# Values times probabilities in two runs of eight heads instead of four runs of four heads, in two attentions

## The diff under test

`values`, `evac`, `turn` and `finish` work on a half of a batch, eight heads, instead of a quarter. One tensor O of two banks replaces the two separate banks: `values` fills both, `evac` copies both with one instruction, `turn` transposes four blocks in one go, and `finish` has one reciprocal, one multiplication (two in the second attention) and one addition for both. The ring of probability tiles Pr grows from 8 to 12 heads. `lparts`, used in the setup of the bias, moves into the memory of that ring.

```diff
@@ -149,7 +149,7 @@
     x, mean, rstd, stats = res["x"], res["mean"], res["rstd"], res["stats"]
     scale = 1.0 / math.sqrt(DH)
     CROW, MROW, KM = 3 * 3 * DH, 96, 96
-    NPART, BUF, NP = ATT_PARTS, ATT_BUF, 8
+    NPART, BUF, NP = ATT_PARTS, ATT_BUF, 12
     BAND = 160
     FIRST = 8
     K0Q, K1Q = S, (P if causal else S)
@@ -173,14 +173,13 @@
         probs = sc.sb("Pr", [P, NP, 2 * S])
         Pr = [probs[:, i] for i in range(NP)]
         FROM = S - BAND
-        osb = [sc.sb(f"osb{i}", [P, S]) for i in range(2)]
-        rc = [sc.sb(f"rc{i}", [P, TB, 4]) for i in range(2)]
-        prod = [sc.sb(f"prod{i}", [P, TB, 4, DH]) for i in range(2)]
+        osb = sc.sb("osb", [P, 2, S])
+        rc = [sc.sb(f"rc{i}", [P, 2, 4 * TB]) for i in range(2)]
+        prod = [sc.sb(f"prod{i}", [P, 2, TB, 4 * DH]) for i in range(2)]
         Sx = [sc.ps(f"Sx{i}", [P, 2 * S]) for i in range(2)]
         SA = [sc.ps(f"SA{i}", [P, 2 * S]) for i in range(2)]
         SB = sc.ps("SB", [P, 2 * S])
-        O = [sc.ps(f"O{i}", [P, 2 * S]) for i in range(2)]
-        OT = [O[i][:, S:2 * S] for i in range(2)]
+        O = sc.ps("O", [P, 2, 2 * S])
 
 
         TURN = sc.ps("TURN", [P, 2 * S])
@@ -399,15 +398,15 @@
                     nc.scalar.activation(parts[:, :, 0, :], qk32[:].rearrange("p (c q) -> p c q", c=2), ACT.Copy)\
                         .then_inc(s["first_part"], 1)
 
-                def evac(b, c):
-                    wait(act, s["pv_done"], 16 * b + 4 * c + 4)
-                    wait(act, s["ot_mm"], 4 * b + c - 1)
-                    nc.scalar.activation(osb[c % 2][:], O[c % 2][:, 0:S], ACT.Copy).then_inc(s["o_ev"], 1)
+                def evac(b, half):
+                    wait(act, s["pv_done"], 16 * b + 8 * half + 8)
+                    wait(act, s["ot_mm"], 2 * b + half)
+                    nc.scalar.activation(osb[:], O[:, :, 0:S], ACT.Copy).then_inc(s["o_ev"], 1)
 
                 def step(b, k, a, x_, m, c, p):
                     for j in range(8):
                         if c:
-                            at = 2 * j % NP
+                            at = (16 * b + 2 * j) % NP
                             wait(act, s["pv_done"], 16 * b + 2 * j + 2 - NP)
                             wait(act, s["sa_mm"] if causal else s["biased"], 8 * b + j + 1)
                             nc.scalar.activation(probs[:, at:at + 2, 0:K0Q], pair(SA[j % 2], K0Q), ACT.Exp)\
@@ -425,10 +424,10 @@
                         if causal and p and j == 4:
                             wait(act, s["yt_mm"], b)
                             nc.scalar.activation(yT[:], TURN[:, 0:S], ACT.Copy).then_inc(s["yt_ev"], 1)
-                        if c and j % 2 == 0 and j:
-                            evac(b, j // 2 - 1)
+                        if c and j == 4:
+                            evac(b, 0)
                         if p and j == 0:
-                            evac(b - 1, 3)
+                            evac(b - 1, 1)
                         if a and j == 0:
                             project(b + 3)
                         if a and j == 1:
@@ -499,24 +498,28 @@
                     part_norm(0, FIRST, part_stats(0), 1)
                 v.wait_ge(w_in, W_ALL)
 
-                def finish(b, k, c):
-                    wait(v, s["ot_mm"], 4 * b + c + 1)
-                    q = c % 2
-                    o4 = OT[q].rearrange("p (t h e) -> p t h e", t=TB, h=4)
-                    n = 3 * (4 * b + c)
-                    nc.vector.reciprocal(rc[q][:], o4[:, :, :, DH]).then_inc(s["cseq"], 1)
+                def finish(b, k, half):
+                    wait(v, s["ot_mm"], 2 * b + half + 1)
+                    o = O[:, :, S:2 * S].rearrange("p c (u e) -> p c u e", e=32)
+                    n = (3 if causal else 2) * (2 * b + half)
+                    nc.vector.reciprocal(rc[half][:], o[:, :, :, DH]).then_inc(s["cseq"], 1)
                     wait(v, s["cseq"], n + 1)
-                    for t in range(TB):
-                        dst = y[k % 2][:, t, 32 * c:32 * c + 32].rearrange("p (h e) -> p h e", h=4) if causal \
-                            else prod[q][:, t]
-                        nc.vector.tensor_tensor(dst, o4[:, t, :, 0:DH],
-                                                rc[q][:, t].unsqueeze(2).to_broadcast([P, 4, DH]),
-                                                ALU.mult).then_inc(s["cseq"], 1)
-                    if not causal:
-                        wait(v, s["cseq"], n + 3)
-                        xs = x[:, bass.ds(TB * b, TB), 32 * c:32 * c + 32]
-                        nc.vector.tensor_tensor(xs, xs, prod[q][:].rearrange("p t h e -> p t (h e)"),
-                                                ALU.add).then_inc(s["fin"], 1)
+                    if causal:
+                        for c in range(2):
+                            at = 64 * half + 32 * c
+                            nc.vector.tensor_tensor(
+                                y[k % 2][:, :, at:at + 32].rearrange("p t (h e) -> p t h e", h=4),
+                                o[:, c, :, 0:DH].rearrange("p (t h) e -> p t h e", t=TB),
+                                rc[half][:, c].rearrange("p (t h) -> p t h", t=TB).unsqueeze(3)
+                                .to_broadcast([P, TB, 4, DH]), ALU.mult).then_inc(s["cseq"], 1)
+                        return
+                    nc.vector.tensor_tensor(prod[half][:].rearrange("p c t (h e) -> p c (t h) e", h=4), o[:, :, :, 0:DH],
+                                            rc[half][:].unsqueeze(3).to_broadcast([P, 2, 4 * TB, DH]),
+                                            ALU.mult).then_inc(s["cseq"], 1)
+                    wait(v, s["cseq"], n + 2)
+                    xs = x[:, TB * b:TB * b + TB, 64 * half:64 * half + 64].rearrange("p t (c m) -> p t c m", c=2)
+                    nc.vector.tensor_tensor(xs, xs, prod[half][:].rearrange("p c t m -> p t c m"),
+                                            ALU.add).then_inc(s["fin"], 1)
 
                 def add_band(b, j):
                     v.wait_ge(s["sa_mm"], 8 * b + j + 1)
@@ -577,12 +580,12 @@
                                 ).then_inc(s["red_done"], 1)
                         if m and j == LATE - 1:
                             split_maxima(b + 1, (k + 1) % 2)
-                        if c and j % 2 == 1 and j > 1:
-                            finish(b, k, (j - 3) // 2)
+                        if c and j == 5:
+                            finish(b, k, 0)
                         if p and j == 1:
-                            finish(b - 1, k + 3, 3)
+                            finish(b - 1, k + 3, 1)
                             if not causal:
-                                wait(v, s["fin"], 4 * b)
+                                wait(v, s["fin"], 2 * b)
                                 for t in range(TB):
                                     nc.vector.bn_stats(stats[:, TB * (b - 1) + t, :], x[:, TB * (b - 1) + t, :])
                         if a and j == 5:
@@ -660,26 +663,27 @@
                                                     start=False, stop=(i == NPART - 1))
                     last.then_inc(s["sb_mm"], 1)
 
-                def values(b, k, c):
-
-                    wait(pe, s["o_ev"], 4 * b + c - 1)
-                    wait(pe, s["cseq"], 3 * (4 * b + c - 1))
-                    wait(pe, s["ea_done"], 8 * b + 2 * c + 2)
-                    wait(pe, s["eb_done"], 8 * b + 2 * c + 2)
-                    for i in range(4):
-                        h, r = 4 * c + i, 32 * i
-                        nc.tensor.matmul(O[c % 2][r:r + 32, 0:S], V[k][:, 0, h, :], Pr[h % NP][:, 0:S],
-                                         start=True, stop=False)
-                    for i in range(4):
-                        h, r = 4 * c + i, 32 * i
-                        nc.tensor.matmul(O[c % 2][r:r + 32, S - K1Q:S], V[k][:, 1, h, :],
-                                         Pr[h % NP][:, K0Q:K0Q + K1Q], start=False, stop=True)\
-                            .then_inc(s["pv_done"], 1)
-
-                def turn(b, c):
-                    wait(pe, s["o_ev"], 4 * b + c + 1)
-                    for t in range(TB):
-                        last = nc.tensor.transpose(OT[c % 2][:, t * P:t * P + P], osb[c % 2][:, t * P:t * P + P], ident[:])
+                def values(b, k, half):
+
+                    wait(pe, s["o_ev"], 2 * b + half)
+                    wait(pe, s["cseq"], (3 if causal else 2) * (2 * b + half))
+                    wait(pe, s["ea_done"], 8 * b + 4 * half + 4)
+                    wait(pe, s["eb_done"], 8 * b + 4 * half + 4)
+                    for c in range(2):
+                        heads = [(8 * half + 4 * c + i, 32 * i) for i in range(4)]
+                        for h, r in heads:
+                            nc.tensor.matmul(O[r:r + 32, c, 0:S], V[k][:, 0, h, :], Pr[(16 * b + h) % NP][:, 0:S],
+                                             start=True, stop=False)
```

(27 more changed lines are left out.)

## The computation

```python
# layer 0, added to x; its input is the layer norm of x
scores = jnp.einsum('bqhd,bkhd->bhqk', q, k) / math.sqrt(dh)
scores = scores + bias[None]                      # relative position bias per head
attn = jax.nn.softmax(scores, axis=-1)
context = jnp.einsum('bhqk,bkhd->bqhd', attn, v).reshape(B, S, D)
...
# layer 1, added to x after a projection
att = jnp.einsum('bthd,bshd->bhts', q, k) * (1.0 / math.sqrt(D))
att = jnp.where(causal, att, -jnp.inf)
att = jax.nn.softmax(att, axis=-1)
y = jnp.einsum('bhts,bshd->bthd', att, v).reshape(b, t, c)
return y @ w_proj + b_proj
```

## The kernel as it stood

| what | value |
|---|---|
| time, median of 3 runs (lowest to highest) | 3902.66 us (3902.37 to 3905.19) |
| span of the profiled execution | 3917.6 us |
| TensorE (PE) busy in the span | 3408.2 us, 87% |
| VectorE (DVE) busy | 2881.1 us, 74% |
| ScalarE (ACT) busy | 1905.4 us, 49% |
| GpSimd (POOL) busy | 1587.4 us, 41% |
| products of V with the probabilities, first to last start | 84.4 to 697.9 us and about 930 to 1466 us |

### One profiled run, no edit

How to read it: one execution, slowest core, us unless ns; L and a number is a source line. 1 busy time by engine, 2 the same in 40 slices (tenths; PEclk the granted TensorE clock), 3 DMA queues, 4 the chain that set the end, 5 groups by cost and what they waited for, 6 DMA issues and landing times. The chain is left out here.

```text
span 3917.6 us, 60844 instructions
## 1 busy us (share of the span) xinstructions
PE 3408.2 (87%) x21095; PEld 2093.4 (53%) x21148; DVE 2881.1 (74%) x6442; ACT 1905.4 (49%) x3463; POOL 1587.4 (41%) x1031
## 2 busy tenths in 40 slices
PE   5999999887999997577757888888886999999987
PEld 3666666555777763344433433343333666666653
DVE  7888888555777767433328999999997777777765
ACT  2555556324665652122227777777773333333325
POOL 2311111452221210488848888888883011111112
PEclk9999999998999998789878999999998999999999
DMA  6333332004444424233333333232331222222211
GB/s 152 93 89 88 88 89 66 1 1 108 99 99 106 98 64 139 52 43 43 44 67 98 92 107 99 94 91 77 103 93 56 90 86 87 88 87 87 88 58 44
DMA packets 244836, 318.41 MB, mean 81 GB/s; under 512 B 46706, under 2 KB 158036, under 8 KB 233893
## 3 DMA queue, kind: packets, MB, share of 16 engines
q1 hardware_dynamic: 210612, 293.22, 27.2%
q0 software_dynamic: 22528, 17.32, 3.4%
q10 hardware_dynamic: 11392, 3.97, 0.5%
HBM read 256.13 MB, written 57.08 MB: 80 GB/s over the span
## 5 line engine op out<-in xcount | busy, mean ns | idle before, releaser
L574 DVE TENSOR_REDUCE a_Mx<-a_Sx 128x2 f32<-128x512 f32 (+1 forms) x1024 | 590.3, 618 | 173.7 <-PE a_Sx L626 128.0
L2215 POOL TENSOR_TENSOR a_inp<-a_dtu,a_Bs 128x1024 f32<-128x1024 f32 x256 | 598.7, 2363 | 28.2 <-DVE a_h L2493 18.1
L2493 DVE TENSOR_TENSOR_SCAN a_h<-a_dA,a_inp 128x1024 f32<-128x1024 f32 x256 | 581.3, 2282 | 33.3 <-ACT a_dA L2376 29.1
L2621 PE MATMUL a_Y<-a_hc,g_ident 128*128 128x512 f32 x1024 | 491.3, 608 | 1.4 <-DVE a_hc L2505 0.6
L347 POOL TENSOR_TENSOR a_rest<-a_qk,a_parts 128x512 f32<-128x512 f32 x64 | 75.3, 1177 | 916.9 <-ACT a_parts L399 916.9
L2376 ACT ACTIVATE a_dA<-a_dtA,a_A 128x512 f32<-128x512 f32 x512 | 331.0, 682 | 138.4 <-DVE a_h L2493 137.5
L413 ACT ACTIVATE a_Pr<-a_SA 128x512 f32<-128x512 f32 x512 | 305.1, 596 | 167.8 <-DVE a_SA L524 79.6
L623 PE MATMUL a_Sx<-att_Kp,att_Qp 96*128 96x256 bf16 (+1 forms) x2048 | 346.1, 261 | 42.1 <-DMA att_Qp<-a_crows 18.2
L1962 ACT ACTIVATE f_sg<-f_GB 128x512 f32<-128x512 f32 x272 | 162.7, 598 | 436.2 <-PE f_GB L2038 436.1
L2088 PEld LDWEIGHTS f_OUT<-g_routed_wd,f_hm 128*128 128x128 f32 x2176 | 280.6, 191 | 123.8 <-issue 90.5
L2621 PEld LDWEIGHTS a_Y<-a_hc,g_ident 128*128 128x128 f32 x1024 | 198.0, 195 | 218.5 <-issue 215.8
(11 more groups left out here) (482 smaller groups left out, 6984.9 us busy)
## 6 DMA issues: line engine op xcount, KB each, us to landing
a_Bs<-a_brows SPq DMA_DIRECT2D x256, 256.0 KB, 3.3
f_Cs<-f_crows SPq DMA_DIRECT2D x512, 128.0 KB, 2.9
att_Qp<-a_packing SPq DMA_DIRECT2D x192, 192.0 KB
att_Kp<-a_packing SPq DMA_DIRECT2D x192, 192.0 KB
a_packing<-a_parts SPq DMA_DIRECT2D x64, 384.0 KB
a_Cs<-a_brows SPq DMA_DIRECT2D x48, 256.0 KB, 4.9
a_packing<-a_parts SPq DMA_DIRECT2D x64, 128.0 KB
g_x<-x SPq DMA_DIRECT2D x8, 512.0 KB, 7.3
```

What stands on the lines that cost most here:

```text
L574: nc.vector.tensor_reduce(Mx[(k + 2 - (j < LATE)) % 2][:, t, 2 * jj:2 * jj + 2], Sx[t][:, 0:2 * wd].rearrange("p (h q) -> p h q", h=2), AX ...
L2215: nc.gpsimd.tensor_tensor(inp[n % Q][:], dtu[k][:], Bs[n % Q][:].unsqueeze(1).to_broadcast([P, CH, GT]), ALU.mult).then_inc(s["mulB"], 1)
L2493: nc.vector.tensor_tensor_scan(h[n % 2][:].rearrange("p c q -> p (c q)"), dA[m % 2][:].rearrange("p c q -> p (c q)"), inp[n % Q][:].rearra ...
L2621: nc.tensor.matmul(Y[c][:], ident[:], hc[i % Q][:, c], start=(i == 0), stop=(i == N - 1))\
```

## Expected

The prediction took TensorE to bound both attentions. 23 us won by merging runs, less about 2 us for the longer run, gave 3882 us, range 3863 to 3905 us.

## Measured

New time over old: 1.014, so slower.

The changed kernel takes 3958.13 us (3954.0 to 3963.02) against 3902.51 us before: ratio 1.014, 95% interval 1.0125 to 1.0154. It is slower by 55.6 us, 1.4%, outside the stated range. The profiled execution spans 3957.8 us. That of before spans 3917.6 us, 15 us above its median, and most of the excess lies behind the second attention; so the spans are not compared here, only stretches of the attentions.

What follows compares the result with a forecast made beforehand.

Steps and rivals of the forecast that it cites:

- TensorE sets the pace, at 97% busy: Both attentions: TensorE busy 555.60 of 570 us and 499.16 of 515 us, so time saved on it shortens the kernel.
- A merged pair saves 0.18 us: Products, both attentions: merged runs pay 0.09 us at end and 0.09 us at head once; 23 us over 128 pairs.
- About 2 us for the longer run: Row-maximum scores about 3.5 us apart across a run instead of 2.56, with two score banks: 2 us lost, mostly first attention.
- Merged copy and division count as nothing: ScalarE and VectorE get fewer, larger instructions: counted as nothing in the second attention, a cushion in the first.
- The strongest way to the other side: First attention: VectorE starves, can't catch up, losing 0.6 us in each of 64 runs, 38 us against 23; slower: 0.12.

## Looking back

### Why the prediction was wrong

**The cause of the loss.** One run of eight heads ends about 0.85 us later than a run of four, and the instructions that wait for it were left where they stood, at most one sub-step behind it and ahead of work that TensorE needs sooner. On ScalarE the copy of the results waited 2.20 us for the run (at most 1.2 us before), with the next exponentials and the row-maximum copy behind it; on VectorE the division waited 0.72 us for the turn, with the next row-maximum reductions behind it. TensorE then waited for both. With the long runs kept, and the copy, the turns and the division of the first half moved behind that work, the kernel took 3911.26 us instead of 3958.13 us (before, on the same chip, 3903.75 us): about 47 of the lost 55.6 us were only in that order. Moving turns and division alone left 22.4 us of the loss, so these carry about 33 us, and the copy on ScalarE about 15 us. With four short runs again and everything else merged, the time was that of before (ratio 0.9994).

The Trainium skill, "PSUM — Partial Sum Buffer", section "Engine vs sequencer instructions", says that the queues of ScalarE and VectorE are strict FIFO. The trace agrees: the bias was added to the scores of an exponential from 295.65 us on, in 0.49 us, but the exponential starts at 298.38 us, behind the copy that waited 2.20 us for the run.

**TensorE sets the pace, at 97% busy: the step that failed.** The prediction turned time saved on TensorE one to one into time of the kernel, because TensorE was busy 555.60 of 570 us. But that holds only while ScalarE and VectorE keep up, and that they keep up depends on where the runs stand. In the changed kernel TensorE's waits for reductions in the first attention (at the weight loads, in 570 us) went from 1.0 to 38.5 us, without VectorE having more to do for a batch; with the short runs put back alone they were 5.9 us. The Trainium skill, "Trainium Kernel Development and Optimization", section "Performance Expectations", calls matmul busy time "a bad metric for how close a kernel is to roofline, because matmuls are pipelined". No run here measures the distance to roofline; what this case shows is that with TensorE 97% busy, time saved on it did not come out of the kernel.

**A merged pair saves 0.18 us: right mechanism, somewhat small.** It saved 0.23 us, by starts of instructions: in the first attention eight heads take 1.87 us where two runs of four took 2.01 us, in the second 1.44 us instead of 1.58 us, and one gap of 0.09 us ahead of a run fell away. Over 128 pairs that is 29 us instead of 23 us. The Trainium skill, "TensorEngine Tiling (Array Packing)", section "Key Properties", says that changing the tiling mode drains TensorE; the gap of 0.09 us between the last 128-column score matmul and the first 32-column product fits that. The saving was there and was eaten by about 81 us of waits.

**About 2 us for the longer run: the term that was far too small.** The prediction took off 2 us because row-maximum scores come further apart, about 3.5 us across a run. The spacing came out so (295.57 to 299.11, 3.54 us), but the longer run cost about 81 us as the change placed it. The prediction looked at the scores for VectorE only and not at what stands behind the copy and the division in the queues.

**Merged copy and division count as nothing: about right.** With short runs and merged copy, turns, division and addition the kernel took 3900.54 us against 3903.75 us, no measurable difference.

**The strongest way to the other side, 3918 us by a starving VectorE in the first attention: the side was right, the mechanism at most a part.** The second attention, which this mechanism left out, lost 0.62 us a batch too, against 0.99 us in the first, and there TensorE waited for ScalarE's exponentials and row-maximum copy. That the order alone returned about 47 us leaves little of the net loss to starving. Against the saving of 29 us it may still count: with the copy, the turns and the division of the first half moved, VectorE still idled 42.5 us in 570 us until the scores behind a run arrived (1.7 us before), and TensorE's weight loads still waited 24.4 us for reductions. How much of this is starving and how much the order behind a batch's second run, which was not moved, was not separated.

**Still open.** Even with the copy, turns and division moved, the 29 us saved on TensorE do not come out: the kernel stays 7.5 us above before. Its second attention is then slightly faster than before (16.97 us a batch instead of 17.08 us), its first still slower (19.65 us instead of 19.46 us), with the 24.4 us of waits for reductions. In the second attention TensorE still waits, ahead of scores, for exponentials to free the banks SA: 20.5 us at the weight loads and 13.5 us at the matmuls in 450 us, against 5.9 us and none before. Putting the input's transposes ahead of the second run did not remove this wait; moving that run behind the projection did in the second attention, but the kernel then took 3990.43 us, with VectorE idle for 2.12 us at once behind that run. No order was found here in which the long runs win.

### What to carry to other kernels

Before merging runs on the busiest engine, list for each in-order queue what stands behind the first instruction that waits for the run, and move the consumer of the run behind the work that the busiest engine needs next; here that order was worth about 47 us and the merging itself 29 us. A busy share of 97% does not say that time saved on the engine leaves the kernel: the short runs between the pieces of work for the other engines were part of the schedule here. Check every attention or stage for itself, since the one with the idler VectorE lost as well, through the order on ScalarE and through VectorE's copy of V behind its division.

### What the runs showed of the hardware that was not expected

Products into four groups of 32 output rows go on without a gap when the run crosses from one result bank to the next: the second set of 8 starts 0.45 us after the first, and the third and fourth follow at 0.43 us each (295.81, 296.26, 296.69, 297.12), so the change of bank costs nothing that shows. One copy of 128x512 from two banks takes 0.60 us on ScalarE, where two of 128x256 took 0.38 us each.
